# Embedding bags and residual MLP: 127-row indirect DMAs on Pool, every 128th sample's rows by SP

**Profile.** One profiled execution on the slowest core, in us unless ns is written; L12 is line 12 of the kernel. 1 busy time (PEld: TensorE's weight loads), 2 busy tenths in 40 slices (PEclk: granted clock), 3 DMA queues, 4 the chain that ended last, 5 costly groups with the idle time before them and its releaser, 6 DMA issues.

```text
span 4274.2 us, 27895 instructions
## 1 busy us (share of the span) xinstructions
PE 2085.2 (49%) x9803; PEld 1759.2 (41%) x9803; DVE 570.0 (13%) x768; ACT 277.3 (6%) x671; POOL 3148.3 (74%) x3334
## 2 busy tenths in 40 slices
PE   0111299113971149711595116941279312896619
PEld 0101187102861138501484105831168201776619
DVE  0011011011111011111111101111112101121201
ACT  0000011000110001100011000100011000111101
POOL 7777777777777777777777777777777777777770
PEclk9555599556995569855798558975589655998859
DMA  4112145122452124421344213432145221455524
GB/s 155 27 27 58 28 154 187 28 58 59 140 169 59 26 71 129 169 59 26 94 124 150 59 26 124 142 103 59 26 127 161 82 58 27 139 183 187 207 58 161
DMA packets 233877, 419.67 MB, mean 98 GB/s; under 512 B 59444, under 2 KB 89477, under 8 KB 233733
## 3 DMA queue, kind: packets, MB, share of 16 engines
q1 hardware_dynamic: 127072, 308.42, 19.5%
q0 software_dynamic: 106496, 109.26, 13.0%
q10 hardware_dynamic: 164, 0.05, 0.0%
HBM read 417.50 MB, written 0.01 MB: 98 GB/s over the span
## 4 chain that ended last, share of the span: by engine, by line
POOL 61%; issue 20%; PE 18%; DMA 1%; POOLq 0%; DVE 0%; ACT 0%; DVEq 0%
POOL rows L185 61%; PE sums L328 17%; PE first_sum L295 1%; DMA rows<-in_emb_table,idx_b 0%; DVE pooled L210 0%; POOLq L181 0%; DMA rows<-in_emb_table,idx_a 0%; PE first_sum L343 0%; POOLq L183 0%; PE turned L275 0%; DMA idx_a<-in_r_x 0%; ACT feat L393 0%; POOLq L100 0%; POOLq L190 0%; DVE presum L233 0%
## 5 line engine op out<-in xcount | busy, mean ns | idle before, releaser
L185 POOL DMA_INDIRECT rows<-in_emb_table,idx_a x1792 | 1695.0, 946 | 548.7 <-issue 545.6
L185 POOL DMA_INDIRECT rows<-in_emb_table,idx_b x1536 | 1452.6, 946 | 468.4 <-issue 467.8
L275 PE MATMUL turned<-ident,pooled 128*128 128x128 f32 x208 | 64.7, 406 | 2164.4 <-DVE pooled L210 2121.9
L275 PEld LDWEIGHTS turned<-ident,pooled 128*128 128x128 f32 x208 | 31.2, 189 | 2196.7 <-DVE pooled L210 2149.1
L328 PE MATMUL sums<-hidden,weights 128*128 128x256 f32 (+1 forms) x4680 | 930.3, 358 | 0.0
L328 PEld LDWEIGHTS sums<-hidden,weights 128*128 128x128 f32 x4680 | 804.1, 190 | 125.6 <-issue 34.6
L210 DVE TENSOR_REDUCE pooled<-rows 128x64 f32<-128x512 f32 x416 | 420.7, 1018 | 2430.3 <-DMA rows<-in_emb_table,idx_b 1679.0
L328 PE MATMUL sums<-feat,weights 128*128 128x256 f32 (+1 forms) x2808 | 544.0, 356 | 0.0
L295 PE MATMUL first_sum<-feat,weights 128*128 128x256 f32 (+1 forms) x1872 | 525.9, 452 | 12.2 <-ACT feat L393 12.2
L328 PEld LDWEIGHTS sums<-feat,weights 128*128 128x128 f32 x2808 | 485.0, 190 | 56.4
L295 PEld LDWEIGHTS first_sum<-feat,weights 128*128 128x128 f32 x1872 | 432.3, 256 | 89.5 <-issue 11.2
(11 more groups left out here) (8 smaller groups left out, 1.3 us busy)
## 6 DMA issues: line engine op xcount, KB each, us to landing
weights<-in_w SPq DMA_DIRECT2D x27, 3584.0 KB
weights<-in_w SPq DMA_DIRECT2D x27, 3072.0 KB
weights<-in_w SPq DMA_DIRECT2D x18, 3328.0 KB
weights<-in_w SPq DMA_DIRECT2D x18, 1664.0 KB
rows<-in_emb_table,idx_a POOLq DMA_INDIRECT x1792, 2.5
rows<-in_emb_table,idx_b POOLq DMA_INDIRECT x1536, 2.4
weights<-in_w SPq DMA_DIRECT2D x9, 1792.0 KB
weights<-in_w SPq DMA_DIRECT2D x9, 1536.0 KB
```

The costliest lines, as they stand in the source:

```text
L185: pool.indirect_dma_start(out=rows[:, s, b * DIM:(b + 1) * DIM], out_offset=None, in_=table, in_offset=bass.IndirectOffsetOnAxis(ap=idx[:, ...
L275: last = nc.tensor.transpose(turned[:, k % 2, u * P:(u + 1) * P], pooled[:, k, u, :], ident[:, :])
```

**Starting point.**

- time, median of 2 runs: 4267.97 us (4267.50 to 4268.43)
- the profiled execution: its span: 4274.2 us
- Pool busy: 3148.3 us, 74%
- TensorE matmuls busy: 2085.2 us, 49%
- VectorE busy: 570.0 us, 13%
- ScalarE busy: 277.3 us, 6%
- DMA traffic: 419.67 MB, mean 98 GB/s
- SP's queue (q1): 127072 packets, 308.42 MB, 19.5% of 16 engines' span
- chain that ended last: POOL 61%; issue 20%; PE 18%; DMA 1%

**Computes.**

```python
pooled = emb_table[x].sum(axis=2)                 # x: 2048 x 26 x 8
feat = pooled.reshape(x.shape[0], -1)             # 2048 x 1664
for w1, b1, w2, b2 in blocks:                     # hidden 1024, 1024, 512
    h = jax.nn.relu(feat @ w1 + b1)
    feat = jax.nn.relu(h @ w2 + b2 + feat)
return jax.nn.sigmoid(feat @ lin_w + lin_b)
```

**Patch.** Pool's indirect DMAs cover partitions 0 to 126. For partition 127, SP waits for the same slot as Pool, loads the eight indices of that sample's bag from SBUF into registers, and issues eight DMAs of one table row each, on a semaphore of its own for each slot. VectorE waits for both semaphores before it adds a slot. The weight pieces, which SP issued in a loop of their own, are issued between the fields: in a wide stage one after every third field, in a narrow one after every second, and those of the last pass at the end. `edge_begun` counts and nobody waits for it.

```diff
+    EDGE = P - 1
@@ gather (Pool)
                     for b in range(BAG):
                         pool.indirect_dma_start(
-                            out=rows[:, s, b * DIM:(b + 1) * DIM], out_offset=None, in_=table,
-                            in_offset=bass.IndirectOffsetOnAxis(ap=idx[:, u, col + b:col + b + 1], axis=0),
+                            out=rows[0:EDGE, s, b * DIM:(b + 1) * DIM], out_offset=None, in_=table,
+                            in_offset=bass.IndirectOffsetOnAxis(ap=idx[0:EDGE, u, col + b:col + b + 1], axis=0),
                         ).then_inc(rows_landed[s], 16)
@@ pool_fields (VectorE)
                     dve.wait_ge(rows_landed[n % SLOTS],
                                 rows_before(p, units) + (n // SLOTS + 1) * BAG * 16)
+                    dve.wait_ge(edge_landed[n % SLOTS],
+                                rows_before(p, units) + (n // SLOTS + 1) * BAG * 16)
@@ SP
+            def next_piece(p, j, more):
+                if j + WSLOTS < PIECE_COUNT or more:
+                    piece_used(p, j)
+                    load_piece((j + WSLOTS) % PIECE_COUNT)
+
+            def stage(p, units, after, after_units, before, step):
+                for n, (g, u, f) in enumerate(field_order(units)):
...
+                    sp.wait_ge(fields_pooled, fields_before(p, units) + (n + 1))
+                    sp.sem_inc(edge_begun, 1)
+                    _, row_of = nc.values_load_multi_w_load_instructions(
+                        idx[EDGE:P, u, col:col + BAG], engines=[mybir.EngineType.SP], min_val=0,
+                        max_val=VOCAB - 1,
+                        skip_runtime_bounds_check_because="every index names a row of the table")
+                    for b in range(BAG):
+                        sp.dma_start(rows[EDGE:P, n % SLOTS, b * DIM:(b + 1) * DIM],
+                                     table[bass.ds(row_of[b], 1), :]).then_inc(edge_landed[n % SLOTS], 16)
+                    if before is None:
+                        if n < WSLOTS:
+                            load_piece(n)
+                    elif n % step == step - 1 and n // step < PIECE_COUNT:
+                        next_piece(before, n // step, True)
...
-            for j in range(WSLOTS):
-                load_piece(j)
-            with sp.Fori(0, WIDE_PASSES - 1) as p:
-                one_pass(p, WIDE, p + 1, WIDE)
-            one_pass(WIDE_PASSES - 1, WIDE, WIDE_PASSES, 1)
-            with sp.Fori(WIDE_PASSES, PASSES - 1) as p:
-                one_pass(p, 1, p + 1, 1)
-            one_pass(PASSES - 1, 1, None, None)
+            stage(0, WIDE, 1, WIDE, None, 0)
+            with sp.Fori(1, WIDE_PASSES - 1) as p:
+                stage(p, WIDE, p + 1, WIDE, p - 1, 3)
+            stage(WIDE_PASSES - 1, WIDE, WIDE_PASSES, 1, WIDE_PASSES - 2, 3)
+            stage(WIDE_PASSES, 1, WIDE_PASSES + 1, 1, WIDE_PASSES - 1, 2)
+            stage(WIDE_PASSES + 1, 1, None, None, WIDE_PASSES, 2)
+            for j in range(PIECE_COUNT):
+                next_piece(PASSES - 1, j, False)
```

More of the change, by code:

```diff
@@ L30, in build_rec @@
     BATCH, FIELDS, BAG = r_x.shape
-    DIM = table.shape[1]
+    VOCAB, DIM = table.shape
     FEATS = FIELDS * DIM
@@ L136, in build_rec @@
         idx_b_loaded = sem("idx_b_loaded")
+        edge_landed = [sem(f"edge_landed_{s}") for s in range(SLOTS)]
+        edge_begun = sem("edge_begun")
         rows_landed = [sem(f"rows_landed_{s}") for s in range(SLOTS)]
@@ L436, in piece_used @@
                     sp.wait_ge(hidden_summed, p * HID + (HID0[i // 2] + c1))
-            def one_pass(p, units, after, after_units):
+            def next_piece(p, j, more):
[4 more added lines that the diff above has]
+                for n, (g, u, f) in enumerate(field_order(units)):
+                    if n == SLOTS and before is not None:
+                        sp.wait_ge(fields_pooled, fields_before(p, units) + (n + 1))
+                        load_idx(p, units, 1)
+                    if (g, u, f) == (0, 0, 0):
+                        sp.wait_ge(idx_a_loaded, p * 16 + 16)
+                        sp.sem_inc(edge_begun, 1)
+                    if (g, u, f) == (IDX_HALF, 0, 0):
+                        sp.wait_ge(idx_b_loaded, p * 16 + 16)
+                        sp.sem_inc(edge_begun, 1)
+                    idx, g0 = (idx_a, 0) if g < IDX_HALF else (idx_b, IDX_HALF)
+                    col = ((g - g0) * FPC + f) * BAG
+                    sp.wait_ge(fields_pooled, fields_before(p, units) + (n + 1))
+                    sp.sem_inc(edge_begun, 1)
+                    _, row_of = nc.values_load_multi_w_load_instructions(
[10 more added lines that the diff above has]
+                        next_piece(before, n // step, True)
@@ L441, in one_pass @@
                 if after is not None:
-                    sp.wait_ge(fields_pooled,
-                               fields_before(p, units) + (SLOTS + IDX_HALF * units * FPC))
+                    sp.wait_ge(fields_pooled, fields_before(p, units) + (SLOTS + IDX_HALF * units * FPC))
                     load_idx(after, after_units, 0)
[L445 to L451, removed]
@@ L465 @@
+            stage(WIDE_PASSES - 1, WIDE, WIDE_PASSES, 1, WIDE_PASSES - 2, 3)
+            assert NARROW_PASSES == 2
+            stage(WIDE_PASSES, 1, WIDE_PASSES + 1, 1, WIDE_PASSES - 1, 2)
+            stage(WIDE_PASSES + 1, 1, None, None, WIDE_PASSES, 2)
+            for j in range(PIECE_COUNT):
+                next_piece(PASSES - 1, j, False)
 _INS = ["r_x", "emb_table", "w1_0", "b1_0", "w2_0", "b2_0", "w1_1", "b1_1", "w2_1", "b2_1",
```

**Predicted.** The prediction took Pool to bound the kernel: 3328 DMAs times 1.114 us (0.81 us plus the 0.30 us gap) is 3707 us, and with the 108 us tail and the start 3820 us, between 3150 and 4450 us.

**Outcome.** Slower: a run takes 165.3% more time than it did.

The changed kernel takes 11325.24 us (median of 2 runs, 11325.14 to 11325.35) against 4267.97 us: 2.653 times as long, 95% interval 2.648 to 2.658. The profiled execution's span is 11323.3 us against 4274.2 us.

The account below looks back on a forecast made before the run.

Parts of the forecast that it names:

- Pool bounds the kernel at 1.25 us a DMA: Pool's 3328 indirect DMAs: 946 ns each plus 0.30 us before nearly each, 4160 us in all.
- 108 us of tail: After Pool's last DMA begins: its landing and the last pass's matrices fill 108 us to the span's end.
- fewer, longer lists: Pool's DMAs: 127 rows no longer divide over 16 engines, so Pool writes fewer, longer lists; 0.81 us a DMA.
- 0.81 us: Pool's time for one 127-row DMA, down from 946 ns; a guess that no row measured.
- The gap of 0.30 us stays: Pool's idle time before nearly each DMA, waiting for nothing, stays at 0.30 us.
- SP's new work fits: On SP, row fetches, weight pieces and register loads fit beside Pool's field of 8.9 us.
- 0.31 us to issue a row: On SP, a DMA of one element took 0.31 us to issue, so eight rows take 2.5 us a field.
- 4.3 us for a weight piece: On SP, a weight piece took 4.3 us; twelve pieces in 52 fields are 1.0 us a field.
- 5 us left for register loads: On SP, register loads, which no row measured, have about 5 us before a field of 8.9 us is late.
- The strongest way to the other side: SP's register loads and address arithmetic above 1.1 us a row: 11 us a field, kernel 4690 us; slower with 0.24.
- a point that the prediction itself had named: Pool's DMAs: 127 rows don't divide over 16 engines; by the skill, 127 partitions put a transfer on one engine.

**Why the prediction was wrong.**

The forecast was 3820 us (3150 to 4450), faster with a chance of 0.57; the kernel took 11325 us.

**The main cause.** An indirect DMA of Pool spreads its rows over the largest number of engines, up to 16, that divides the row count. 127 is prime, so one engine gets all 127 rows. Pool does not thereby write less: it fills the lists of all 16 engines to the same length, 15 of them with entries of 4 bytes that move no row, 2048 entries in place of 144. The longer lists take a DMA from 946 to 2548 ns of Pool's time, and Pool bounds the kernel. With nothing changed but the row count, 127 in place of 128 (and the slots set to zero at the start), the kernel took 11367 us, the whole of the loss. An entry is counted on one list, completion included:

| rows per DMA | rows by engine | entries per list | Pool busy, ns | time, us |
|---|---|---|---|---|
| 128 | 8 on 16 | 9 | 946 | 4268 |
| 120 | 8 on 15 | 9 | 982 | 4400 |
| 126 (SP's row fetches kept) | 9 on 14 | 10 | 997 | 4450 |
| 124 | 31 on 4 | 32 | 1289 | 5424 |
| 122 | 61 on 2 | 62 | 1667 | 6682 |
| 113 | 113 on 1 | 114 | 2362 | 10613 |
| 127, SP's fetches left out | 127 on 1 | 128 | 2548 | 11367 |
| 127, the change | 127 on 1 | 128 | 2548 | 11325 |

From 62 to 128 entries the DMA grows by 881 ns, 13.3 ns for one more entry on each of the 16 lists; from 10 to 32 by 292 ns, also 13.3; from 32 to 62 by 378 ns, 12.6. The bytes of Pool's queue agree with the lengths of the lists in every row of the table. In every run all 16 lists had the same length, so it isn't shown whether the time goes into the entries of the 15 engines without rows or into the length of the longest list, whatever the others hold.

By the Trainium skill, "DMA: Bandwidth & Descriptors", section "Why a DMA increments its semaphore by 16 and not by 1", the number of engines is the largest up to 16 that divides the slowest dimension of both access patterns, with 127 partitions given as a case of one engine. The traces agree at all seven counts: the row packets fall into 16, 15, 14, 4, 2, 1 and 1 equal shares for 128, 120, 126, 124, 122, 113 and 127 rows.

Step by step:

- *Pool bounds the kernel at 1.25 us a DMA, 108 us of tail behind it.* Right (113 us of tail after), and it is why the error was so costly: 5331 us of busy time and 1716 us of idle time added on Pool give 7047 of the 7049 us by which the span grew.
- *127 rows no longer divide over 16 engines, so Pool will write fewer, longer lists, and a DMA falls to 0.81 us.* The step that failed. The uneven split and the longer list are right. "Fewer" is wrong: all 16 lists are written, each as long as the longest, and the DMA rose to 2.55 us, three times the 0.81 us of the forecast's sum. Even the sign was a guess: the rows of before hold one row count only, and the sum rested on a number that none of them carried. The range was drawn around that guess and around SP, and had no case of a dearer DMA on Pool.
- *The gap of 0.30 us stays.* Right for seven DMAs of eight. Before the eighth came a pause of 3.9 us in the median, 1716 us more idle time in all, a quarter of the loss. It comes with 127 rows whether SP fetches rows or not (1751 us without), and with 113 rows, and not with 122, 124, 126, 120 or 128. It ends about 1 us after the last packet of Pool's queue has ended, so the lists have run empty by then. Which limit triggers it was not settled.
- *SP's new work fits: 0.31 us to issue a row, 4.3 us for a weight piece (1.0 us a field), and 5 us left for register loads.* Right that it fits, though two of its terms were off. Eight fetches took 3.36 us, not 2.5, and one load of all eight indices about 1.0 us. The 4.3 us were the mean of the first four pieces at the start of the kernel before, of 0.54, 0.56, 5.37 and 10.76 us; the median of all 108 pieces there is 0.37 us. With Pool at 126 rows and SP's fetches kept, the kernel took 4450.07 us, 178 us more than before, of which Pool's 50 ns a DMA and the later start behind the zeroing of the slots explain 174.
- *The strongest way to the other side is SP's register loads and address arithmetic, 4690 us.* The wrong rival. SP spent 5424 us waiting for slots. The real one lay in a point that the prediction itself had named, a count that doesn't divide over the engines: it never asked whether that could make a DMA dearer for Pool.

Would the change have paid with a better count? The table says no count tried is cheaper than 128: none of the smaller counts made the DMA shorter than 946 ns. Pool's DMAs at 126 rows, with SP's fetches kept, made the kernel 4.2% slower. A smaller multiple of 16, such as 112, was not tried.

**What to carry to other kernels.**

Keep the row count of an indirect DMA on Pool one that splits over all 16 engines, as 128 does (no other multiple of 16 was run here); if some rows have to be left out, look at the largest divisor up to 16 of what is left before anything else, since 126 and 127 rows differ by a factor of 2.5 in the kernel's time. When a bound engine's instruction is changed in shape and the profile holds only the old shape, its new cost is unknown in both directions: give it a wide range or measure one such DMA by itself. Bytes per DMA in the queue row of the profile's page, against the bytes of the rows, show when lists are padded; the packets alone don't, for they stayed at 32 a DMA with 126 and with 120 rows.

**What the hardware showed beyond what was expected.**

- Engines without rows still get a list as long as the others': 7620 of the 40,196 bytes per DMA with 127 rows are 4-byte entries on 15 engines.
- Pool's time for an indirect DMA goes with the length of the lists, not with the rows: 12.6 to 13.4 ns for one more entry on each of 16 lists where ten or more entries were added, and 36 ns more for rows on 15 engines instead of 16 at the same length. By the Trainium skill, "DMA: Bandwidth & Descriptors", section "Anatomy of one DMA — SWDGE (gpsimd) path", descriptor generation (the writing of these entries) is a small, variable part of a DMA's fixed cost. Here Pool was busy for 0.95 us of each indirect DMA at the cheapest and for 2.55 us with 127 rows, and in this kernel, bound by Pool, that is the largest term. The measurement decides.
- From issue to landing, a DMA took 2.5 us (median) with 128 rows and 5.8 us with 127, all on one engine. The changed kernel's line, of the view of the instructions on `rows`:

```profile
DMA to landing us min/median/max: 5.4/5.8/12.2
```

- With lists of 114 and 128 entries Pool stopped once in eight DMAs until its queue had run dry (416 such pauses with 127 rows, 415 with 113); with lists of up to 62 no gap was over 0.5 us.
